# A tower kernel on one core: the split hidden activations are turned by TensorE and copied out of PSUM, where a DMA transpose turned them before

**Trace summary.** The page is one execution under the profiler, slowest core; times in us unless marked ns, Lnnn a source line. Parts: engine busy times, 40 slices in busy tenths (PEclk is TensorE's granted clock), DMA queues, the critical chain, the costliest instruction groups (busy, mean ns, idle before and its releaser), DMA issues.

```text
span 2069.4 us, 33128 instructions
## 1 busy us (share of the span) xinstructions
PE 1837.7 (89%) x9876; PEld 1042.3 (50%) x9876; DVE 1722.9 (83%) x3392; ACT 1156.4 (56%) x3291; POOL 626.7 (30%) x787
## 2 busy tenths in 40 slices
PE   0477712999999999999999999999999999999999
PEld 0365511555555555555555555555555555555554
DVE  8999936888888888888888888888888888888873
ACT  6699935455555555555555555555555555555542
POOL 3000023333333333333333333333333333333321
PEclk9988965999999999999999999999999999999999
DMA  6277784677776777667677777766676766677752
GB/s 227 70 222 225 208 259 151 205 234 233 226 219 226 227 232 226 217 217 224 222 228 222 228 233 233 227 219 226 227 231 220 221 220 220 225 225 223 232 184 92
DMA packets 320775, 445.14 MB, mean 215 GB/s; under 512 B 212976, under 2 KB 213360, under 8 KB 320624
## 3 DMA queue, kind: packets, MB, share of 16 engines
q1 hardware_dynamic: 274672, 277.07, 43.1%
q0 software_dynamic: 46080, 167.79, 24.7%
HBM read 260.25 MB, written 134.22 MB: 191 GB/s over the span
## 4 chain that ended last, share of the span: by engine, by line
PE 29%; DVE 22%; issue 11%; ACT 10%; POOL 9%; DVEq 5%; DMA 1%; POOLq 0%; ACTq 0%; SPq 0%
PE acc L1121 14%; PE acc L1129 9%; POOL gb L838 6%; ACT hs L886 5%; DVE evn L1000 4%; ACT sq L896 3%; PE tr L1152 3%; PE fe L1146 2%; DVE pw L1020 2%; DVE part_sum L978 2%; DVE x L990 2%; DVE x L982 2%; POOL odd L814 2%; DVE fh L1027 2%; DVEq L1002 1%
## 5 line engine op out<-in xcount | busy, mean ns | idle before, releaser
L1121 PE MATMUL acc<-w,xT 128*128 128x512 f16 x3072 | 693.7, 379 | 0.0
L1121 PEld LDWEIGHTS acc<-w,xT 128*128 128x128 f16 x3072 | 300.4, 98 | 322.3
L838 POOL DMA_INDIRECT gb<-k_twice,lag x320 | 306.6, 958 | 282.9 <-DVEq L1065 203.7
L1129 PE MATMUL acc<-u,hT 128*128 128x512 f16 x1536 | 352.2, 379 | 0.0
L1114 PE MATMUL hps<-d,xT 128*128 128x512 f16 x1536 | 344.4, 381 | 0.0
L978 DVE SCALAR_TENSOR_TENSOR part_sum<-gb,wfac,part_sum 128x1024 f32<-128x1024 f32 x256 | 328.3, 1283 | 11.6 <-DMA gb<-k_twice,lag 2.1
L824 POOL TENSOR_TENSOR n<-c,mhalf 128x1 f32<-128x1 f32 x64 | 36.6, 571 | 808.2 <-DVEq L968 808.2
L1114 PEld LDWEIGHTS hps<-d,xT 128*128 128x128 f16 x1536 | 151.5, 102 | 168.4 <-issue 3.6
L1129 PEld LDWEIGHTS acc<-u,hT 128*128 128x128 f16 x1536 | 150.3, 98 | 167.0
L1138 PE MATMUL fe<-fwd,foT 128*128 128x256 f16 x1536 | 181.9, 276 | 32.3 <-DMA foT<-fh 31.0
L879 ACT ACTIVATE fh<-fo 128x1024 f16<-128x1024 f32 x64 | 67.7, 1057 | 254.2 <-DVE fo L1006 144.3
(11 more groups left out here) (189 smaller groups left out, 2717.7 us busy)
## 6 DMA issues: line engine op xcount, KB each, us to landing
k_twice<-kt SPq DMA_DIRECT2D x128, 512.0 KB, 3.6
k_rows<-kst SPq DMA_DIRECT2D x64, 512.0 KB, 6.3
kt<-k_rows SPq DMA_DIRECT2D x64, 512.0 KB, 9.2
kb<-k_rows SPq DMA_DIRECT2D x64, 512.0 KB, 7.7
out<-x SPq DMA_DIRECT2D x64, 512.0 KB, 10.5
gb<-k_twice,lag POOLq DMA_INDIRECT x320, 8.2
wa<-in_w_re SPq DMA_DIRECT2D x16, 256.0 KB, 2.8
wb<-in_w_im SPq DMA_DIRECT2D x16, 256.0 KB, 3.0
```

What stands on the lines that cost most here:

```text
L838: G.indirect_dma_start(gb[:, s], None, twice[u % 2], bass.IndirectOffsetOnAxis(ap=lag[:, s:s + 1], axis=0)).then_inc(gathered[s], 16)
L1121: m = mm(acc[:, o], x[:, a, c], w16[:, b, c, o * 512:(o + 1) * 512], start=c == 0 and (a, b) == (0, 0), stop=False, skip_group_check=True)
L1129: m = mm(acc[:, o], hT[:, a, c], u16[:, b, c, o * 512:(o + 1) * 512], start=False, stop=c == RC - 1 and a == 1, skip_group_check=True)
```

**Old kernel.**

| what | before |
|---|---|
| median of three runs | 2071.18 us (2069.63 to 2071.99) |
| the profiled execution | 2071.18 us, span 2069.4 us |
| PE (TensorE matmul) busy | 1837.7 us, 89% of the span |
| DVE (VectorE) busy | 1722.9 us, 83% |
| ACT (ScalarE) busy | 1156.4 us, 56% |
| POOL (GpSimd) busy | 626.7 us, 30% |
| the `hT` transpose by DMA | 60 between 400 and 2000 us, median 3.3 us from issue to landing |

**Task.**

```python
def _L0_attn_ref(x):
    f = jnp.fft.rfft(xh, axis=-1)
    corr = jnp.fft.irfft(f * jnp.conj(f), n=L, axis=-1)
    weights, delay = jax.lax.top_k(corr, top_k)          # top_k = 6
    tmp_corr = jax.nn.softmax(weights, axis=-1)
    pattern = jnp.take_along_axis(xh[:, :, :, None, :], idx, axis=-1)
    return jnp.sum(pattern * tmp_corr[..., None], axis=-2)[:, 0]

def _L0_ffn_ref(x, W_org, lora_down, lora_up, lora_keys, Wq):
    base = jnp.einsum('bsi,oi->bso', x, W_org)
    q = jnp.einsum('bi,ki->bk', x.mean(axis=1), Wq)
    scores = jnp.einsum('bk,ek->be', q, lora_keys) / math.sqrt(K)
    coeffs = jax.nn.softmax(scores, axis=-1)
    h = jnp.einsum('bsi,eir->bser', x, lora_down)        # E = 8, R = 64
    delta = jnp.einsum('be,bser,ero->bso', coeffs, h, lora_up)
    return base + delta * (SCALE * MULTIPLIER)

h = _L0_tok_ref(L0_tok_log_dt, L0_tok_Lambda, x, 1024)
h = h + _L0_attn_ref(_layernorm(h, axis=-1))
h = h + _L0_ffn_ref(_layernorm(h, axis=-1), ...)
```

**Change tried.**

`hs` is no longer split before it is turned. TensorE turns the float32 `hs` by four transposes into `tr[:, 1]`, right after those of `pw`; ScalarE copies that from PSUM to the high half of `hT`, and VectorE subtracts to get the low half. The buffer `hh` and the DMA transpose of it go. On VectorE the fourth gathered row (s = 3) is summed before `pw` and no longer after `pT`, and the subtraction for `hT` stands after the fifth. On TensorE two chunks of `lora_up` stand before the transposes of `x2n` (`ROW_AT` is 2, was 1), and two after.

```diff
--- before.py
+++ after.py
@@ -625,7 +625,6 @@
         x2n = sb("x2n", [P, L])
         xT = sb("xT", [P, 2, 2, IC, P], F16)
         hs = sb("hs", [P, ER])
-        hh = sb("hh", [P, 2, ER], F16)
         hT = sb("hT", [P, 2, RC, P], F16)
         mean_of = sb("mean_of", [P, P])
         xsum = sb("xsum", [P, IC])
@@ -677,7 +676,7 @@
         names = ("row_sum mean1 row_squares stats1 rstd1 norm1 kept1 xn_ready fold_even even_folded fold_odd1 fold_odd fold_hi fold_lo fold_turned "
                  "f_done sq_done p_ready t2_done pT_hi pT_lo i_done o_copied corr_done vals_ready wexp_done "
                  "wf_ready acc0_done x2_ready stats2 rstd2 norm2 x2n_ready t3_done xT_hi xT_lo down_done sc_ready "
-                 "mean_done smax_done sexp_done coef_ready hs_ready h_hi h_lo h_turned base_done acc_done out_ready").split()
+                 "mean_done smax_done sexp_done coef_ready hs_ready h_tr hT_hi hT_lo base_done acc_done out_ready").split()
         S = {n: sem(n) for n in names}
         gathered = [sem(f"gathered{s}") for s in range(GATHERS)]
         may_gather = sem("may_gather")
@@ -737,7 +736,7 @@
                 gone_need = number(r, 2, u + 2)
                 init_need = number(r, 2, u + 3)
 
-                fold_need, h_need = number(r, 2, u + 4), number(r, 2, u + 1)
+                fold_need = number(r, 2, u + 4)
                 if has(r, u, 4):
 
                     if not isinstance(r, int) or 2 * r + u + 2 >= 0:
@@ -747,12 +746,6 @@
                 if has(r, u, -1):
                     sp.wait_ge(S["out_ready"], out_need)
                     sp.dma_start(out_rows[bass.ds(rowm, H), :], x2[:, tm]).then_inc(out_stored[tm], 16)
-                if has(r, u, 0):
-
-                    sp.wait_ge(S["h_lo"], h_need)
-                    sp.sem_inc(source_ready, 1)
-                    sp.dma_start(hT[:, :, :, :].rearrange("p a c h -> p (a c) h"),
-                                 hh[:, :, :].rearrange("p a f -> p (a f)"), transpose=True).then_inc(S["h_turned"], 16)
                 if has(r, u, 3):
 
                     sp.wait_ge(S["fold_lo"], fold_need)
@@ -879,16 +872,12 @@
                     A(fh[:, 0], fo[:, :, :].rearrange("p a b -> p (a b)"), ACT.Copy).then_inc(S["fold_hi"], 1)
                 if has(r, u, 0):
 
-                    upto(act, "h_lo", r, u, -1)
+                    upto(act, "h_tr", r, u, -1)
                     upto(act, "coef_ready", r, u, 0)
                     upto(act, "down_done", r, u, 0)
                     for e in range(E):
                         last = A(hs[:, e * R:(e + 1) * R], hps[:, e * R:(e + 1) * R], ACT.Copy, scale=coef[:, e:e + 1])
                     last.then_inc(S["hs_ready"], 1)
-
-                    upto(act, "h_turned", r, u, -1, 16)
-                    upto(act, "hs_ready", r, u, 0)
-                    A(hh[:, 0], hs[:, :], ACT.Copy).then_inc(S["h_hi"], 1)
                 if has(r, u, 2):
 
                     upto(act, "p_ready", r, u, 1)
@@ -899,6 +888,11 @@
                     upto(act, "i_done", r, u, 1)
                     upto(act, "t2_done", r, u, 2)
                     A(pT[:, 0].rearrange("p c h -> p (c h)"), tr[:, 0], ACT.Copy).then_inc(S["pT_hi"], 1)
+                if has(r, u, 0):
+
+                    upto(act, "acc_done", r, u, -1)
+                    upto(act, "h_tr", r, u, 0)
+                    A(hT[:, 0].rearrange("p c h -> p (c h)"), tr[:, 1], ACT.Copy).then_inc(S["hT_hi"], 1)
                 if has(r, u, 2):
                     upto(act, "corr_done", r, u, 1)
                     upto(act, "i_done", r, u, 2)
@@ -1011,7 +1005,7 @@
                     ts(coef[:, :], ex8[:, :], soft[:, 3:4]).then_inc(S["coef_ready"], 1)
                 if has(r, u, 1):
                     upto(dve, "acc0_done", r, u, 1)
-                    for s in range(0, 3):
+                    for s in range(0, 4):
                         gather_sum(r, u, s)
                 if has(r, u, 2):
 
@@ -1019,9 +1013,6 @@
                     upto(dve, "sq_done", r, u, 2)
                     V.tensor_tensor(pw[:, :], sq[:, 0], sq[:, 1], ALU.add).then_inc(S["p_ready"], 1)
                     V.tensor_copy(nk[:, :], n1[:, u % 2]).then_inc(S["kept1"], 1)
-                if has(r, u, 0):
-                    upto(dve, "h_hi", r, u, 0)
-                    V.tensor_tensor(hh[:, 1], hs[:, :], hh[:, 0], ALU.subtract).then_inc(S["h_lo"], 1)
                 if has(r, u, 3):
                     upto(dve, "fold_hi", r, u, 3)
                     V.tensor_tensor(fh[:, 1], fo[:, :, :].rearrange("p a b -> p (a b)"), fh[:, 0], ALU.subtract)\
@@ -1031,8 +1022,11 @@
                     V.tensor_tensor(pT[:, 1].rearrange("p c h -> p (c h)"), tr[:, 0],
                                     pT[:, 0].rearrange("p c h -> p (c h)"), ALU.subtract).then_inc(S["pT_lo"], 1)
                 if has(r, u, 1):
-                    gather_sum(r, u, 3)
                     gather_sum(r, u, 4)
+                if has(r, u, 0):
+                    upto(dve, "hT_hi", r, u, 0)
+                    V.tensor_tensor(hT[:, 1].rearrange("p c h -> p (c h)"), tr[:, 1],
+                                    hT[:, 0].rearrange("p c h -> p (c h)"), ALU.subtract).then_inc(S["hT_lo"], 1)
                 if has(r, u, 1):
                     dve.drain()
                     stats(x2[:, (u + 1) % 2], st2, mv2, c2, "stats2")
@@ -1177,6 +1171,8 @@
                     upto(pe, "p_ready", r, u, 2)
                     transposes(tr[:, 0], pw[:, :], 4).then_inc(S["t2_done"], 1)
                 if has(r, u, 0):
+                    upto(pe, "hs_ready", r, u, 0)
+                    transposes(tr[:, 1], hs[:, :], RC).then_inc(S["h_tr"], 1)
                     base(x, range(TURN_AT, BACK_AT))
                 if has(r, u, 2):
                     upto(pe, "sq_done", r, u, 2)
@@ -1189,18 +1185,18 @@
                 if has(r, u, 0):
                     if at(r, u, 0):
                         pe.wait_ge(up_lo, 1)
-                    upto(pe, "h_turned", r, u, 0, 16)
+                    upto(pe, "hT_lo", r, u, 0)
                     lora_up(range(0, ROW_AT))
                 if has(r, u, 1):
                     upto(pe, "x2n_ready", r, u, 1)
                     if has(r, u, 2):
                         upto(pe, "pT_lo", r, u, 2)
                     if has(r, u, 0):
-                        upto(pe, "xT_lo", r, u, 0, 2)
+                        upto(pe, "hT_lo", r, u, 0)
                     transposes(tr_flat, x2n[:, :], 8).then_inc(S["t3_done"], 1)
                 if has(r, u, 0):
                     lora_up(range(ROW_AT, RC)).then_inc(S["acc_done"], 1)
-            TURN_AT, BACK_AT, ROW_AT = 2, 4, 1
+            TURN_AT, BACK_AT, ROW_AT = 2, 4, 2
             steps(pe, step)
 
 
```

**Outcome.** Change in run time: +5.4%.

The changed kernel takes 2182.51 us, the kernel before 2070.74 us in the runs beside it: 1.054 times as long, 95% interval 1.0522 to 1.0559, or 111.8 us more.

A forecast was written before the change was run, and what follows sets the result against it. The prediction took TensorE to bound the steady steps. Its terms, 0.4 + 0.85 + 0.8 - 0.5 = 1.55 us a step, over 62 steps 96 us, led from 2071.2 to 2167 us, between 2120 and 2205.

The forecast's parts named there:

- four more transposes: On TensorE, four transposes behind the four of `pw` were to cost about 0.4 us a step.
- a fourth sum ahead of `pw`: On VectorE, a fourth sum before `pw` was to make `pw` 0.85 us later, which TensorE waits out in full.
- a late `sc` from the order of `lora_up`: Two chunks, about 2.6 us, hide 3.45 us from the transposes of `x2n` to `sc`; TensorE starts about 0.8 us late.
- the premise that work added to TensorE lengthens the step: TensorE bounds the steady steps, waiting only for `pw`, 0.45 us each; added work or waits lengthen the 26.6 us step.
- 0.5 us comes back: Gathers and `xn` stand earlier against `acc`'s end, VectorE's folding collides less with GpSimd: 0.5 us a step taken off.
- That `sq` comes earlier without the high copy helps nothing: Ahead of `pw`, earlier `sq` without the high copy of `hh` gains nothing, as the fourth sum ends last.
- The going of the DMA transpose gives nothing: The DMA transpose has about 9 us until its reader, so removing it was to gain nothing.

**Why the prediction was right, and where its sum was not.**

The forecast was 2167 us, between 2120 and 2205; the kernel took 2182.5 us. Direction and size were right, and so were the three costs that it named: four more transposes, a fourth sum ahead of `pw`, and a late `sc` from the order of `lora_up`. Their sizes were less so, and in part offset each other, and the premise that work added to TensorE lengthens the step has support in the runs only with the new order of `lora_up`.

**The main cause is the order of `lora_up`, in company with the fourth sum.** With two chunks of `lora_up` behind the transposes of `x2n` and not three, TensorE has 1.3 us less to do while ScalarE and VectorE make `xT` and `sc`, and waits 0.97 us a step for `sc`. With this order alone put back in the changed kernel, it took 2104.0 us: 78.5 of the 111.8 us came back. Alone in the kernel before, the same order cost 37.9 us. With the sum alone put back, 46.8 us came back. In the changed kernel one chain fills the whole step of 28.5 us: TensorE from the transposes of `pw` to those of `x2n` (12.6 us), ScalarE's `xT` and behind it `xn`, GpSimd's `odd`, then VectorE's folding and four sums up to the next `pw`. The order of `lora_up` put the transposes of `x2n` later in it, and the sum lies in it too. The parts put in one after another, with TensorE's time line between three points of a step (us, means of the steps between 400 and 2000 us):

| | before | two chunks of `lora_up` ahead | and `hs` turned by TensorE | and the fourth sum ahead of `pw`: the changed kernel |
|---|---|---|---|---|
| kernel | 2070.9 | 2108.8 | 2135.7 | 2182.5 |
| step | 26.78 | 27.33 | 27.77 | 28.53 |
| transposes of `pw` to those of `x2n` | 10.88 | 12.12 | 12.56 | 12.61 |
| from there to `mean`, TensorE's product on `sc` | 4.76 | 4.59 | 4.60 | 4.60 |
| from there to the next transposes of `pw` | 11.14 | 10.62 | 10.62 | 11.32 |

In another order the parts have other prices:

| added to | new order of `lora_up` | fourth sum ahead of `pw` | both |
|---|---|---|---|
| `hs` turned by TensorE, old orders, 2104.8 us | +30.9 | -0.8 | +77.7 |

The two together cost 47.6 us more than one by one.

**"The late `sc` costs 0.8 us a step": the mechanism was right, the size too small.** Six matmuls, 1.30 us, moved ahead of the transposes of `x2n`, and the way from these transposes to `mean` became only 0.16 us shorter: 1.14 us a step on TensorE's time line. The prediction had set the 3.45 us to the end of `sc` against 2.6 us of matmuls; `mean` starts 0.14 us after `sc` ends (1018.39, 1018.53), and the overlap of neighbouring matmuls is lost with the stop. What the step pays of it depends on the rest. Where the fourth sum was not ahead of `pw`, TensorE came so late to the transposes of `pw` that its wait for `pw` vanished (11.14 to 10.62 us in the table), and the order cost 0.46 us a step (with `hs` turned by TensorE, 30.9 us) or 0.55 us (in the kernel before, 37.9 us). With the sum ahead it cost 1.24 us (78.5 us).

**"The fourth sum delays `pw` by 0.85 us, which TensorE waits out in full, and 0.5 us comes back": near in size for the changed kernel, but not as told.** Together these two terms are 0.35 us; TensorE's way from `mean` to the next transposes of `pw` grew by 0.18 us, and its wait for `pw` from 0.45 to 0.54 us. What the sum costs depends on the order of `lora_up`. With the old order its place made no difference (2104.0 and 2104.8 us, both with `hs` turned by TensorE). Moved from behind `pw` to ahead of it, it also brings the gathers out 1.4 us sooner, so that GpSimd's `odd` ends sooner and VectorE's `evn`, which ends 0.56 us after it, falls from 2.35 to 0.98 us. The prediction had named this relief and taken off 0.5 us; there it was worth the whole sum. With the new order this relief is gone: in the changed kernel `odd` waits for `xn` (74.1 us in 56 steps), which ScalarE makes behind `xT` and so after the late transposes of `x2n`, and sooner gathers help nothing. So behind the late `sc` the sum costs 46.8 us, 0.75 us a step, and is a large part of the loss after all.

**"TensorE bounds the steady steps, so what is added to it lengthens the step": wrong with the old order of `lora_up`, with the new one right for what was added here.** The page had TensorE busy in nine tenths of every steady slice, with one short wait, 0.45 us a step for `pw`. That wait is the mark of a second loop, over VectorE and GpSimd: VectorE writes `lag`, the indices of the gathers; GpSimd issues five gathers and then makes `odd`; VectorE ends `evn` behind it, folds, adds the gathered rows, makes `pw`, and comes to the next `lag`. Its parts add up to the whole step of the kernel before, 26.8 us. With both orders put back (that of `lora_up` and that of the sums, so that only the way of making `hT` differs from before), doing the transposes of `hs` twice added 0.43 us of TensorE's time a step and only 2.1 us to the kernel. With the order of `lora_up` alone put back, a delay of 0.58 us ahead of the gathers, on an engine busy 29% of the span, lengthened a step by 0.55 us. Neither test was made in the kernel before itself.

With the new order it is otherwise. The kernel before with the new order of `lora_up` took 2108.8 us; with `hs` turned by TensorE as well it took 2135.7 us. These 26.9 us are 0.44 us a step, the 0.43 us of the four transposes, and they lie between the transposes of `pw` and those of `x2n` (12.12 and 12.56 us in the table). So the 0.4 us set down for the transposes was right in size and, where the order of `lora_up` is the new one, in its reason too. In the changed kernel the chain that fills the step goes through the same stretch of TensorE; that they are paid there in full follows from the trace and was not tried by itself.

**The way `hT` is made costs 34 us (0.53 us a step) with the old orders, and not as TensorE's time.** The loop of VectorE and GpSimd shows where it goes. From the start of `pw` to the end of the last write of `lag` it has 11.85 us before and 12.17 us with `hs` turned by TensorE: VectorE waits 0.23 us for ScalarE's copy of `pT`, a wait that the subtraction for `hh` had filled before. From the end of `odd` to the end of VectorE's folding it has 1.94 and 2.40 us: in the kernel before `evn` started early enough in 31 of 59 steps to be done before `odd` began (median 0.69 us), and with the new way it was held until behind `odd` in 55 of 58 (median 2.35 us). From there to the next `pw` it has 4.75 and 4.48 us, as VectorE no longer waits for `sq` (0.34 us a step before). Why `evn` comes later against `odd` was not tried by itself.

**"That `sq` comes earlier without the high copy helps nothing": right for the changed kernel.** The sums end last there; VectorE does not wait for `sq`.

**"The going of the DMA transpose gives nothing": nothing speaks against it.** TensorE had not waited for `hT` in the kernel before, where its only wait was for `pw`. Gathers landed in 6.5 us and not 8.2, `kt` in 7.8 and not 9.2, and the kernel is slower all the same. No run took the DMA away alone.

**What was luck.** On TensorE's time line the terms measure 0.43 us for the transposes (0.4 forecast), 1.14 us for the late `sc` (0.8), and 0.18 us for `pw` and the relief together (0.35), 1.75 us in all and not 1.55. One term was too small and one too large. That the premise on TensorE fitted the changed kernel is luck as well: what the prediction read it from was the kernel before, where the trace and the runs speak for another loop.

**How `evn` is held.** With both orders put back `evn` was recorded as started ahead of `odd` in every step, 0.59 us in the one shown (1020.26 and 1020.85), and took 2.43 us, ending 0.56 us after `odd`, which took its usual 1.28 us. In this kernel and in the kernel before every lead up to 0.63 us ended so, and with every lead from 0.67 us on, about its own duration, it was done in 0.69 us. The Trainium skill's page "SBUF — State Buffer", in "SBUF: two separate sides", says that VectorE and GpSimd share one pair of ports as an exclusive lock: a VectorE operation with two SBUF inputs and a GpSimd operation that reads SBUF exclude each other for a whole instruction. The trace agrees in that `evn` ends a steady 0.56 us after `odd` in the steps where it was held. By the same page whichever starts first gets the pair; here the measurement differs, or the recorded start is not that of the lock.

**What to carry to other kernels.**

An engine that is nearly always busy and has one short wait in each step need not be what sets the step: that wait can tell of a second loop as long as its own, and work added to the busy engine may be free while a short delay on an engine at 29% is paid in full. Which of two such loops binds can change with another part of the same change: 0.43 us of transposes cost 0.03 us a step with one order of `lora_up`, when done a second time, and 0.44 us with the other, when first put in. So a part is priced in the company in which it will run. Before pricing an instruction that moves, follow both places round the loop: moved within one loop it cost nothing here, and moved across a point where another engine is released it shifts that engine as well. Work that hides a chain on other engines (here three chunks of matmuls over 3.45 us) has to be counted against the length of that chain before any of it is moved ahead.

**What the runs showed of the hardware.**

A gather on GpSimd started 0.92 us after its indices were written, but a plain addition on the same engine 0.3 us after them (1024.74 to 1025.04), and the gather behind it 0.16 us after the addition's end: of an addition of 1.04 us put ahead of the gathers only 0.58 us delayed them. An operation of VectorE that was recorded as started 0.59 us, and in another run 0.16 us, ahead of one of GpSimd that read the same tile still ended 0.56 us after it, as those did that started later; with a lead of 0.70 us it ran in 0.69 us. TensorE went from the first transpose of `pw` to the next chunk of `base` in 0.49 us with its four transposes alone, in 0.92 us with four more behind them, and in 1.36 us with eight more (1027.41 to 1028.77).
